# A two-layer token tower: another order of work in the relu attention, and unused products on TensorE at four places

**Profile.** How to read it: one execution, slowest core, us unless ns; L and a number is a source line. 1 busy time by engine, 2 the same in 40 slices (tenths; PEclk the granted TensorE clock), 3 DMA queues, 4 the chain that set the end, 5 groups by cost and what they waited for, 6 DMA issues and landing times. The chain is left out here.

```text
span 1516.2 us, 32690 instructions
## 1 busy us (share of the span) xinstructions
PE 1362.4 (90%) x11542; PEld 829.4 (55%) x11543; DVE 1007.0 (66%) x2436; ACT 745.1 (49%) x1152; POOL 303.3 (20%) x374
## 2 busy tenths in 40 slices
PE   4868999999999999764999968889887989999997
PEld 3622333333333322654999945555554579999974
DVE  5977999999999980575344346876635953444437
ACT  3777887888888889322333322222123433333321
POOL 6140000000000000001444410000000046565640
PEclk9988999999999999985999979999999999999999
DMA  3660111111111100831111110100001511111236
GB/s 103 203 166 1 43 43 43 43 44 40 33 27 33 41 2 2 218 116 48 36 35 31 33 31 12 36 22 12 22 12 56 153 43 57 57 59 55 60 86 205
DMA packets 66527, 89.55 MB, mean 59 GB/s; under 512 B 16309, under 2 KB 51688, under 8 KB 65400
## 3 DMA queue, kind: packets, MB, share of 16 engines
q1 hardware_dynamic: 54856, 65.09, 15.0%
q0 software_dynamic: 11568, 23.07, 5.5%
HBM read 60.25 MB, written 27.87 MB: 58 GB/s over the span
## 5 line engine op out<-in xcount | busy, mean ns | idle before, releaser
L619 DVE TENSOR_REDUCE sa_half_max<-psum 128x1 f32<-128x512 f32 x680 | 421.6, 682 | 22.2 <-PE psum L777 21.2
L679 ACT ACTIVATE sa_probs<-psum 128x1024 f32<-128x1024 f32 x384 | 372.1, 1021 | 80.8 <-PE psum L761 79.0
L800 PE MATMUL psum<-sa_probs,sa_v_ext 128*32 128x512 f32 x1536 | 205.4, 607 | 0.6 <-ACT sa_probs L679 0.6
L1640 DVE TENSOR_TENSOR ex_g<-ex_silu,psum 128x384 f32<-128x384 f32 (+1 forms) x110 | 66.0, 600 | 173.9 <-PE psum L1772 169.5
L1772 PE MATMUL psum<-ex_xt,ex_w_a 128*128 128x128 f32 x1476 | 179.9, 279 | 0.0
L1772 PEld LDWEIGHTS psum<-ex_xt,ex_w_a 128*128 128x128 f32 x1476 | 169.3, 192 | 6.9 <-issue 0.2
L757 PE MATMUL psum<-q_main,k_main 64*128 64x512 bf16 x768 | 149.5, 379 | 5.0 <-ACT sa_probs L679 2.4
L761 PE MATMUL psum<-q_rest,k_rest 33*128 33x512 bf16 x768 | 149.4, 379 | 0.0
L1605 ACT ACTIVATE ex_silu<-psum 128x384 f32<-128x384 f32 (+1 forms) x110 | 58.2, 529 | 185.4 <-PE psum L1772 185.1
L777 PE MATMUL psum<-k_main,q_main 64*128 64x512 bf16 x680 | 148.8, 385 | 0.0
L777 PEld LDWEIGHTS psum<-k_main,q_main 64*128 64x128 bf16 x680 | 48.7, 93 | 175.2 <-DVE sa_half_max L619 138.7
(11 more groups left out here) (313 smaller groups left out, 1910.5 us busy)
## 6 DMA issues: line engine op xcount, KB each, us to landing
qk_parts<-qk_split SPq DMA_DIRECT2D x16, 384.0 KB, 3.2
q_main<-qk_parts SPq DMA_DIRECT2D x96, 64.0 KB, 2.2
k_main<-qk_parts SPq DMA_DIRECT2D x96, 64.0 KB, 2.2
attn<-y_rows SPq DMA_DIRECT2D x16, 384.0 KB, 6.3
qk_parts<-qk_split SPq DMA_DIRECT2D x16, 192.0 KB, 4.0
q_rest<-qk_parts SPq DMA_DIRECT2D x48, 64.0 KB, 2.2
k_rest<-qk_parts SPq DMA_DIRECT2D x48, 64.0 KB, 2.2
w_e_down<-e_down SPq DMA_DIRECT2D x1, 3072.0 KB, 33.7
```

Of the source, the lines that this page charges most:

```text
L619: nc.vector.tensor_reduce(half_max[:, n % NG, hd, qt, half:half + 1], ps[:, 4 + r, :], AX.X, ALU.max).then_inc(ring_free[r], 1)
L679: nc.scalar.activation(probs[:, st % 2, 2 * pair:2 * pair + 2, :], ps[:, 2 * pair:2 * pair + 2, :], ACT.Exp, scale=SCALE0).then_inc(exp_do ...
L800: last = nc.tensor.matmul(ps[hd * W:(hd + 1) * W, OUT, :], v_ext[:, g, kt, hd, :], probs[:, st % 2, hd, :], start=(kt == 0), stop=(kt == T ...
```

**Timings so far.**

| | before |
| --- | --- |
| time, median of 3 runs | 1518.79 us (1516.3 to 1519.04) |
| profiled execution | 1517.88 us, span 1516.2 us |
| mean granted TensorE clock | 0.962 |
| PE, DVE, ACT busy | 1362.4, 1007.0, 745.1 us (90%, 66%, 49%) |
| close of the softmax attention | starts near 613 us |
| first experts | TensorE's first transpose at 707.39 us, its last product near 884 us |
| relu attention and close | TensorE's first transpose at 896.42 us |

**Reference program.**

```python
h = take(weight.T, x)                       # 4096 tokens x 192
h = h + L0_attn(layernorm(h))               # 12 heads of 16, softmax over 1024 keys
h = h + L0_ffn(layernorm(h))                # 8 experts, the best one of each token, SiLU-gated, width 512
h = h + L1_attn(layernorm(h))               # relu features, see below
h = h + L1_ffn(layernorm(h))                # 8 experts, the best two, width 384, and one shared expert

def L1_attn(x):                             # per head, d = 16, m = 64 features
    qp = relu((q * d**-0.25) @ proj.T) + 0.001
    kp = relu((k * d**-0.25) @ proj.T) + 0.001
    d_inv = 1 / (qp @ kp.sum(tokens))
    out = (qp @ (kp.T @ v)) * d_inv
    return out @ w_proj.T + b_proj
```

**Modification.** At four places TensorE gets products of the identity with itself, into a PSUM bank that nobody reads before it is written again: 8 at the end of the softmax attention, 5 in the close after the first transposes, 18 at the start of the first layer's experts, and 22 at the start of the relu attention. In the relu attention's loop the lists of all three engines are put in another order:

- VectorE does the statistics of a coming chunk (now `c+3`) after the divisions and ahead of adding the projection to `h`, and the second layer norm's statistics at the end of the iteration; the second layer norm's `normalise2` moves ahead, `invert` stands ahead of `normalise`, and `normalise` lies between the query features.
- TensorE transposes the coming chunk's first half and the second layer norm's rows after `accumulate`.
- ScalarE takes its two square roots ahead of the copies of `q` and `k`.

```diff
@@ softmax_attention, behind the loop over all steps
+            keep_running(nc, s, 0, 8)
@@ close_attention
             transpose_rows(0)
+            keep_running(nc, s, PS_T, 5)
             pe.wait_ge(weights, START + 64)
@@
+def keep_running(nc, s, bank, count):
+    for _ in range(count):
+        nc.tensor.matmul(s.psum[:, bank, 0:P], s.ident[:], s.ident[:], start=True, stop=True)
@@ experts, TensorE
+            if layer == 0:
+                keep_running(nc, s, 5, 18)
             for u in range(2):
                 load_owner(0, u)
@@ relu_attention_and_close, order of the ring
-            order += close_units(c - 3, ["x2"]) + close_units(c - 2, ["iv", "po"]) + close_units(c - 3, ["lg"])
+            order += close_units(c - 2, ["iv"]) + close_units(c - 3, ["x2"]) + close_units(c - 2, ["po"]) + close_units(c - 3, ["lg"])
@@ VectorE
+            statistics(2)
             for c in range(CHUNKS):
-                if c >= 3:
-                    add_out(c - 3)
                 for p in range(PA):
                     features(("kf", c, p), k_feat[:, c % 2, p, :])
                 if c and c % 2 == 0:
                     read_context(c // 2 - 1)
-                if c + 2 < CHUNKS:
-                    statistics(c + 2)
                 if c >= 3:
-                    statistics2(c - 3)
+                    normalise2(c - 3)
                 for p in range(PA, PAIRS):
                     features(("kf", c, p), k_feat[:, c % 2, p, :])
+                if c >= 2:
+                    invert(c - 2)
+                for p in range(PA):
+                    features(("qf", c, p), q_feat[:, p, c % 2, :])
                 if c + 2 < CHUNKS:
                     normalise(c + 2)
-                if c >= 2:
-                    invert(c - 2)
-                if c >= 3:
-                    normalise2(c - 3)
-                for p in range(PAIRS):
+                for p in range(PA, PAIRS):
                     features(("qf", c, p), q_feat[:, p, c % 2, :])
                 if c >= 2:
                     divide(c - 2)
-            add_out(C5)
-            statistics2(C5)
+                if c + 3 < CHUNKS:
+                    statistics(c + 3)
+                if c >= 2:
+                    add_out(c - 2)
+                    statistics2(c - 2)
@@ ScalarE
             for c in range(CHUNKS):
-                if c + 1 < CHUNKS:
-                    copy_qk(c + 1)
                 if c + 2 < CHUNKS:
                     root(c + 2)
                 if c >= 3:
                     root2(c - 3)
+                if c + 1 < CHUNKS:
+                    copy_qk(c + 1)
...
-                if c + 2 < CHUNKS:
-                    copy_xt(c + 2, 0)
-                if c >= 3:
-                    copy_x2(c - 3)
                 if c % 2:
...
                 if c + 2 < CHUNKS:
+                    copy_xt(c + 2, 0)
+                if c >= 3:
+                    copy_x2(c - 3)
+                if c + 2 < CHUNKS:
                     copy_xt(c + 2, 1)
                 if c >= 3:
                     take_logits(c - 3)
+            root2(C5)
             shared_silu(nc, act, s, 0)
             copy_logits(C5 - 1)
-            root2(C5)
@@ TensorE
+            keep_running(nc, s, PS_C, 22)
             transpose(0, 0)
...
                 if c + 1 < CHUNKS:
                     project_v(c + 1)
-                if c + 2 < CHUNKS:
-                    transpose(c + 2, 0)
                 q_features(c, range(PA, PAIRS))
-                if c >= 3:
-                    transpose_x2(c - 3)
                 if c >= 2:
                     spread_inverse(c - 2)
                 accumulate(c)
+                if c + 2 < CHUNKS:
+                    transpose(c + 2, 0)
+                if c >= 3:
+                    transpose_x2(c - 3)
                 if c + 2 < CHUNKS:
                     transpose(c + 2, 1)
```

**Estimate beforehand.** TensorE was taken to lead where the change acts, at half clock at three stage starts. Products gain 2.6 + 1.4 + 3 = 7 us and the order 4 us: 11 us less, 1507.5 us, range 1499 to 1514 us.

**After the run.** The kernel now needs 0.73% less time.

The kernel took 1506.64 us (1503.29 to 1507.65), beside 1517.79 us for the kernel before: a ratio of 0.9927, 95% interval 0.9914 to 0.9940. The profiled execution took 1507.08 us, its span is 1505.4 us, and the mean granted clock is 0.967.

The account below looks back on a forecast made before the run.

Parts of the forecast that it names:

- the losses at the starts of the close and the experts follow from the granted clock: Close and first experts: work at half clock takes twice as long; products that raise the clock gain 2.6 and 1.4 us.
- few tenths given back: Start of the first experts: the 18 products run over their idle time and cost a few tenths of a microsecond.
- the start of the relu attention gives 3 us: Start of the relu attention: 22 products fit into the 12.52 us wait; if the clock is up by then, 3 us gained.
- the way to the other side: Clock falls again in idle time behind the products, and second statistics hold TensorE: about 1523 us; slower had 0.06.
- the order gives 4 us over eight chunks: Relu attention's loop: new order gains 4 us, part of TensorE's idle time, less new waits between two close transposes.
- the earlier reciprocal is what helps: Relu attention's loop: inverting earlier removes TensorE's 5.5 us wait, part of the order's 4 us.
- the rival, that the second statistics hold TensorE ahead of the next key features: Relu attention's loop: they hold TensorE a microsecond per chunk; with the clock falling again about 1523 us; slower 0.06.

**Why the prediction was right, and where a term was off.**

The change made the kernel 11 us faster (1517.79 to 1506.64 us, ratio 0.9927, 0.9914 to 0.9940), where 1507.5 us was forecast. The main cause has two halves. The unused products alone took the kernel from 1516.84 to 1512.19 us (ratio 0.9968), because TensorE starts the close and the first experts at full clock, and the relu attention at full clock in part. The new order alone took it to 1512.41 us (ratio 0.9968), because VectorE's list no longer holds TensorE up: TensorE's 5.5 us of waiting for the reciprocal are gone. With VectorE's list and ScalarE's two square roots put back, products and TensorE's new order left in, those 5.5 us were back and the kernel took 1514.30 us. The near hit of the total is partly luck: the relu attention's start gave half of its term, and the close and the experts gave more than theirs. (11 us less than the 1518.79 us of the page before would also be 1507.8 us, not 1507.5 us.)

In what follows the loop of the relu attention is told by steps, each from one chunk's projection of q and k to the next one's, with the chunks counted from 0; the last step goes from chunk 7's projection to the shared expert.

- **Step: the losses at the starts of the close and the experts follow from the granted clock.** This held. The forecast was 2.6 us for the close and 1.4 us for the first experts; measured, from starts in the timelines, were 2.9 us (63.0 to 60.1, from the close's first transpose to its last) and 2.05 us (43.8 to 41.7, from there to the products of the second pair of token tiles). The close took 60.0 to 60.2 us in every kernel with the products, and 63.0 and 65.8 us in the two without. In the second of these the clock was at half for 17.0 us instead of 6.8 us, so there the products are worth more. The experts gained more than forecast because the forecast read the clock from 710 us on, and before the change it was at half from ahead of the first transposes (707.39 us) until 713.5 us: the transposes of the first tokens, too, now run at full clock, 0.60 instead of 1.09 us. The 18 products ran over by 0.46 us, the "few tenths given back" of the forecast. The Trainium skill's page "TensorE: Matmul & The Clock Gate" says, under "What's actually happening", that "the default state is throttled, and activity releases the throttle"; the 36 instructions of the 18 products ahead of the experts agree, as the first block of real products behind them takes 2.06 us, where it took 3.78 us before.
- **Step: the start of the relu attention gives 3 us.** This is the mis-sized term: it gave 1.5 us (17.5 to 16.0, from its first transpose to the second chunk's projection). The 22 products did bring the clock up, but it fell again over the first projection of q and k (0.83 over the ten microseconds from 890). Those 3.4 us at half clock cost about 1.7 us by estimate, half of their length, which is what is missing from the term. The prediction had named such a fall as the way to the other side, and blamed the idle time behind the products. That reason was wrong: with 29 products instead of 22 the idle time ahead of the first transpose fell from 1.72 to 0.31 us, and the start took the same 16.0 us at the same 0.83. What is left between the products and the projection are two transposes of 0.66 and 0.63 us, with waits of 0.77 and 0.68 us for copies. That they are what the clock falls for was not tested.
- **Step: the order gives 4 us over eight chunks.** The size held: 4.4 us with the order alone, 4.0 us in the seven steps of the two traces, about 5.7 us by estimate with the clock at full in both. How it is spread was not foreseen. The first two steps got 0.7 us longer, by the wait between the two transposes that now follow each other (0.77 us in each, 4.0 instead of 1.7 us in all), as the prediction had feared, and the third 1.0 us. The gain is in the step from chunk 5 to chunk 6 (30.3 to 27.1 us) and in the last one (46.8 to 42.4 us). In the last one TensorE had waited 2.20 and 1.33 us for query features, and 1.43 us is left; with the second layer norm's statistics alone put back it was 3.39 us and the step took 44.5 us. Another 1.7 us of that step, by estimate, is the clock, which was at half for 6.8 us before and 3.4 us after.
- **Step: the earlier reciprocal is what helps.** In part. TensorE's 5.5 us of waiting for it did go, and what it cost was more than its length. In the step from chunk 5 to chunk 6 TensorE waited 1.26 us for the key features and 1.95 us for the reciprocal, and the clock fell to half behind these waits in all three traces of kernels with the old list, for 3.4, 13.6 and 10.3 us. In the six traces with the new list, or with one of its moves undone, the reciprocal's wait there is at most 0.44 us and the clock stayed at full at that place. TensorE's lines there, before:

```profile
1010.59 1.14 PE L2317 MATMUL psum<-ra_qk,ra_feat_a 32*128 32x512 f32 x8 [1.26 <-DVE sh_work L2030]
1013.67 0.81 PE L2294 MATMUL psum<-ra_wv_full,ra_xt 128*128 128x192 f32 x2 [1.95 <-DVE ra_inv L2060]
```

No single move carries this. With the normalisation put back ahead of the reciprocal the kernel took 1506.68 us, with the statistics put back among the key features 1505.58 us, and with the second statistics put back 1503.80 us; none is told apart from the change in the time. That is not to say that each is free: with the normalisation back, five steps that can be compared at the same clock are 0.3 to 0.8 us longer each, and in its trace the clock was at half in the loop for 6.8 instead of 13.7 us, which by estimate makes up for it. Undone together the three bring the 5.5 us back, and the gain is gone. VectorE has slack, 1.74 us ahead of the reciprocal in that step after the change, which takes up most of the normalisation's 2.1 us and not all three pieces of work. VectorE's timeline in that step, before and after:

```profile
1004.07 1.40 DVE L1983 SCALAR_TENSOR_TENSOR h<-ra_rows,gate,h 128x192 f32<-128x192 bf16 x4 [0.50 <-DVE ra_context L2051]
1005.58 1.14 DVE L118 BATCH_NORM_STATS2 ra_stats<-h 128x6 f32<-128x192 f32 x4
...
1007.34 1.14 DVE L118 BATCH_NORM_STATS2 ra_stats<-h 128x6 f32<-128x192 f32 x4
...
1009.20 1.29 DVE L2030 TENSOR_SCALAR sh_work<-psum 128x512 f32<-128x512 f32 x2
...
1012.58 0.95 DVE L2060 RECIPROCAL ra_inv<-psum 128x128 f32<-128x128 f32 x1
...
1026.73 0.56 DVE L2012 TENSOR_TENSOR h<-h,psum 128x384 f32<-128x384 f32 x1 [2.91 <-PE psum L2434]
```

```profile
1005.28 1.29 DVE L2040 TENSOR_SCALAR sh_work<-psum 128x512 f32<-128x512 f32 x2 [2.03 <-PE psum L2339]
...
1008.31 0.96 DVE L2070 RECIPROCAL ra_inv<-psum 128x128 f32<-128x128 f32 x1 [1.74 <-PE psum L2400]
...
1016.69 1.39 DVE L1993 SCALAR_TENSOR_TENSOR h<-ra_rows,gate,h 128x192 f32<-128x192 bf16 x4
1018.18 1.14 DVE L118 BATCH_NORM_STATS2 ra_stats<-h 128x6 f32<-128x192 f32 x4
...
1020.20 0.55 DVE L2022 TENSOR_TENSOR h<-h,psum 128x384 f32<-128x384 f32 x1 [0.19 <-PE psum L2444]
```

Before, both layer norms' statistics (L118) lie ahead of the last key features, the reciprocal starts without a wait (VectorE is the late one), and VectorE then stands 2.91 us waiting for the projection. After, VectorE waits ahead of the reciprocal (it is early), and the coming chunk's statistics lie in the wait for the projection, of which 0.19 us is left.

- **Step: the rival, that the second statistics hold TensorE ahead of the next key features.** It happened, at a smaller price than the microsecond per chunk that was feared: TensorE's wait for these features grew from 6.4 to 9.4 us in all. With these statistics alone put back it was 6.3 us and the step from chunk 3 to chunk 4 was 1.3 us shorter, but the last step was 2.1 us longer; in the time that kernel, 1503.80 us, is not told apart from the change.

**What to carry to other kernels.**

Where TensorE comes out of an idle stretch into work that the next stage waits for, read the granted clock over that work: half of the time that it is busy at the low level is the most that products without use can win, if they fit into the idle time. Look for it at every start of a stage, and check the clock behind the products, too: here it was lost again over the first projection. When work is moved off a late engine's list, undo the moves both one by one and together, and compare steps at the same clock: with slack ahead of the waiting instruction one move alone costs less than its work, and a clock that happens to stay up hides what is left.

**What the runs showed of the hardware.**

The clock also falls inside a loop in which TensorE is busy nearly all of the time. In the kernel before, at 1013.9 us, behind waits of 1.26 and 1.95 us, the granted clock was 0.50 for 3.4 us; with the products alone it was 0.50 for 13.6 us at the same place, and the step took 34.4 instead of 30.3 us. After the change it fell behind a wait of 1.55 us at 997.7 us, and in another run of the same loop, behind the same wait of 1.55 us, it did not. Counted over the projections of chunks 4 to 7 in all nine traces: behind waits of 1.43 to 2.15 us it fell at 9 of 20, behind waits of 0.85 to 0.98 us at none of 16. So a wait of TensorE's can cost more than its length, the trace of one execution doesn't say how often it will, and of two kernels' loops only steps at the same clock should be compared. The Trainium skill's page "TensorE: Matmul & The Clock Gate" describes, under "A second HAM failure mode: psum-queue depth-cycling", another kernel (bf16, 512 columns) in which short idle times between groups of products make the clock go down and up again; these traces agree that short waits are enough, with 0.50 and 0.51 in the windows named here.
